# The Hartley layer of a spectral kernel takes re minus im in place of re and im

**Trace summary.** One profiled execution on the slowest core, in us unless ns is written; L12 is line 12 of the kernel. 1 busy time (PEld: TensorE's weight loads), 2 busy tenths in 40 slices (PEclk: granted clock), 3 DMA queues, 4 the chain that ended last, 5 costly groups with the idle time before them and its releaser, 6 DMA issues.

```text
span 5548.8 us, 124179 instructions
## 1 busy us (share of the span) xinstructions
PE 5363.2 (97%) x45904; PEld 2997.9 (54%) x45904; DVE 3267.0 (59%) x5517; ACT 1745.2 (31%) x3448; POOL 2862.3 (52%) x2310
## 2 busy tenths in 40 slices
PE   6999999999999999999999999999999999999999
PEld 4464464645647456474564745647455474554745
DVE  5565656656566565665656556565565655656556
ACT  2242332423324233242332423324233242332423
POOL 3826628265282753817537174371744727447173
PEclk9999999999999999999999999999999999999999
DMA  4022040220402204021040210303113030120401
GB/s 104 5 52 51 1 102 2 52 51 1 102 2 52 51 1 102 2 60 43 9 95 2 70 33 19 85 2 79 25 27 76 2 90 13 38 66 1 98 6 46
DMA packets 569937, 238.39 MB, mean 43 GB/s; under 512 B 561008, under 2 KB 563056, under 8 KB 569328
## 3 DMA queue, kind: packets, MB, share of 16 engines
q1 hardware_dynamic: 569328, 230.07, 17.5%
HBM read 129.36 MB, written 100.66 MB: 41 GB/s over the span
## 4 chain that ended last, share of the span: by engine, by line
PE 96%; DVE 2%; issue 1%; ACT 1%; DMA 0%; SPq 0%; POOL 0%; DVEq 0%; ACTq 0%; POOLq 0%
PE bank L492 56%; PE bank L468 6%; PE bank L678 6%; PE bank L483 4%; PE bank L613 4%; PE bank L692 3%; PE bank L690 3%; PE bank L667 3%; PE bank L607 2%; PE bank L605 2%; PE bank L606 2%; PE bank L485 2%; DVE S L769 1%; DVE S L767 1%; ACT O L727 0%
## 5 line engine op out<-in xcount | busy, mean ns | idle before, releaser
L492 PE MATMUL bank<-S,M 64*64 64x512 f32 (+1 forms) x15552 | 1830.2, 555 | 59.8 <-DVE S L769 30.4
L492 PE MATMUL bank<-O,M 64*64 64x512 f32 (+1 forms) x15552 | 1826.9, 556 | 1.6
L767 DVE SCALAR_TENSOR_TENSOR S<-bank,prm,S 128x512 f32<-128x512 f32 x1152 | 858.0, 745 | 1349.0 <-PE bank L492 1349.0
L727 ACT ACTIVATE O<-bank,prm 128x512 f32<-128x512 f32 (+1 forms) x1296 | 803.2, 650 | 2307.9 <-PE bank L492 2269.4
L492 PEld LDWEIGHTS bank<-S,M 64*64 64x64 f32 x15552 | 736.0, 133 | 1030.1 <-issue 1006.1
L492 PEld LDWEIGHTS bank<-O,M 64*64 64x64 f32 x15552 | 740.0, 133 | 827.3 <-issue 808.6
L429 POOL TENSOR_SCALAR S<-S,prm 128x1024 f32<-128x1024 f32 (+1 forms) x432 | 1132.0, 2620 | 0.5
L421 POOL TENSOR_TENSOR mark<-const 1x1 f32<-1x1 f32 x576 | 107.1, 186 | 1611.7 <-PE bank L492 1332.8
L769 DVE SCALAR_TENSOR_TENSOR S<-bank,prm,S 128x512 f32<-128x512 f32 x1152 | 864.9, 751 | 40.6
L432 POOL TENSOR_SCALAR S<-S,prm 128x512 f32<-128x512 f32 x384 | 596.7, 1554 | 0.0
L395 POOL TENSOR_TENSOR w_in<-w_in,const 128x768 f32<-128x768 f32 x16 | 23.5, 1467 | 990.6 <-DMA par_in<-par 990.6
(11 more groups left out here) (69 smaller groups left out, 4928.8 us busy)
## 6 DMA issues: line engine op xcount, KB each, us to landing
T<-x SPq DMA_DIRECT2D x68, 768.0 KB, 8.9
T<-x SPq DMA_DIRECT2D x34, 1536.0 KB, 14.0
out<-ring_own SPq DMA_DIRECT2D x256, 192.0 KB, 3.1
out<-O SPq DMA_DIRECT2D x240, 192.0 KB, 3.0
w_in<-w SPq DMA_DIRECT2D x48, 384.0 KB, 2.9
hw_in<-hw SPq DMA_DIRECT2D x16, 144.0 KB, 2.6
out<-O SPq DMA_DIRECT2D x16, 144.0 KB, 2.2
const<-consts SPq DMA_DIRECT2D x1, 889.0 KB, 11.4
```

What stands on the lines that cost most here:

```text
L492: return mm(o[c * NB:(c + 1) * NB, 0:n], m[r * NB:(r + 1) * NB, col:col + NB], v[r * NB:(r + 1) * NB], start=start, stop=stop)
L727: act.activation(O1[s % 2][0:rows, t, 0:n], mix_bank(t)[0:rows, 0:n], ACT.Relu, bias=bias).then_inc(o1_ready, 1)
L767: dve.scalar_tensor_tensor(v, y, q[0:rows, hi:hi + 1], v, ALU.max, ALU.add).then_inc(upper_added, 1)
```

**Starting point.**

- time, median of 3 (lowest to highest): 5550.69 us (5549.49 to 5551.19)
- the profiled execution: its time, its span: 5550.65 us, 5548.8 us
- TensorE matmul busy: 5363.2 us, 97% of the span
- VectorE busy: 3267.0 us, 59%
- GpSimd busy: 2862.3 us, 52%
- ScalarE busy: 1745.2 us, 31%
- granted TensorE clock: 0.997 of full speed
- DMA: 43 GB/s on average
- chain of waits that ended last: TensorE 96%, VectorE 2%, issue 1%, ScalarE 1%

**Task.**

```python
# layers 0 to 2
xh = jnp.fft.rfft2(x, axes=(1, 2)).reshape(B, H, Wf, 8, 96)
o1r = relu(ein(xr, w1[0]) - ein(xi, w1[1]) + b1[0])
o1i = relu(ein(xi, w1[0]) + ein(xr, w1[1]) + b1[1])
o2r = ein(o1r, w2[0]) - ein(o1i, w2[1]) + b2[0]
o2i = ein(o1i, w2[0]) + ein(o1r, w2[1]) + b2[1]
out = irfft2(softshrink(o2r) + 1j * softshrink(o2i)) + x
# layer 3 (Hartley)
f = jnp.fft.fft2(x, axes=(1, 2), norm='ortho')
Xh = (f.real - f.imag)[:, :, :Wf].reshape(B, H, Wf, 8, 96)
o1 = relu(ein(Xh, w1[0]) + b1[0])
o2 = ein(o1, w2[0]) + b2[0]
y = ifft2(softshrink(o2)).real + x
```

**Change tried.** In the Hartley layer the first product was h1 times re less h1 times im, in four products: two over SA (re and 32 channels of im, by HM_A) and two over the halves of SB (by HM_B). Now transfers copy im's rows from SA and SB to partitions 0 to 95 of one of three buffers that lie in ring_own (the buffer of output rows), GpSimd subtracts them from re, and two products over 96 partitions are left. The re bias of the Hartley layer goes from GpSimd to ScalarE, which adds it after the subtraction; VectorE waits for it there. GpSimd forms the first two differences during the last complex steps (AHEAD) and starts to fold the next unit's rows at step 7 and not 9 (FOLD_AT). The loops of all engines but SyncE are written out for eight units and not for the two images.

```diff
-FOLD_AT = 9
+FOLD_AT = 7
+AHEAD = 2
+UNROLL = 8
...
+        DIFFS = 3
+        diff = [ring_own[0:CB, i * 8 * P:(i + 1) * 8 * P].rearrange("p (k s) -> p k s", s=P) for i in range(DIFFS)]
...
                 sp.wait_ge(w_ready, (u + 1) * NLAYER)
                 sp.wait_ge(hw_ready, u + 1)
+                sp.nop(nofuse=True)
+                for r in range(4, RING):
+                    sp.wait_ge(stored[r], u * STORES[r] + 1)
+                    sp.nop(nofuse=True)
+                for i, (p, n) in enumerate(GROUPS):
+                    if i == EDGES:
+                        sp.wait_ge(edge_done, u * (NLAYER + 1) + NLAYER)
+                    else:
+                        sp.wait_ge(mlp_taken, u * N_TILE + first_tile(N_COMPLEX - N_G + i + 1))
+                    sp.nop(nofuse=True)
+                    if i >= DIFFS:
+                        sp.wait_ge(mix_done, u * N_TILE + first_tile(N_COMPLEX + i - DIFFS + 1))
+                    im, b = diff[i % DIFFS], part_b(i)
+                    sp.dma_start(im[0:P - CB, 0:2 * n, :], SA[CB:P, p:p + 2 * n, :]).then_inc(im_moved[i % DIFFS], 16)
+                    sp.dma_start(im[P - CB:CB, 0:n, :], b[0:NB]).then_inc(im_moved[i % DIFFS], 16)
+                    sp.dma_start(im[P - CB:CB, n:2 * n, :], b[NB:P]).then_inc(im_moved[i % DIFFS], 16)
...
+            def take_difference(u, i):
+                p, n = GROUPS[i]
+                pool.wait_ge(im_moved[i % DIFFS], u * (48 * N_G // DIFFS) + 48 * (i // DIFFS + 1))
+                v = diff[i % DIFFS][:, 0:2 * n, :]
+                pool.tensor_tensor(v, SA[0:CB, p:p + 2 * n, :], v, ALU.subtract).then_inc(diff_ready, 1)
...
-            with pool.Fori(0, n_blk) as block_of:
-                for image in range(n_img):
-                    u = Unit(block_of, image, n_img)
+            with pool.Fori(0, n_unit // UNROLL) as turn:
+                for i_unit in range(UNROLL):
+                    u = Unit(turn, i_unit)
                     scale_weights(u, 0)
                     place_weights(u, 0)
-                    for s in range(N_STEP):
+                    for s in range(N_COMPLEX):
                         layer, i = divmod(s, N_G)
                         add_bias(u, s)
+                        if s + AHEAD >= N_COMPLEX:
+                            take_difference(u, s + AHEAD - N_COMPLEX)
                         if 0 <= s - FOLD_AT < NCHUNK:
                             fold(pool, s - FOLD_AT, u + 1)
...
+                    for i in range(AHEAD, N_G):
+                        take_difference(u, i)
                     pool.wait_ge(mlp_taken, u * N_TILE + N_TILE)
...
-                if layer == 0:
+                if s >= N_COMPLEX:
+                    pe.wait_ge(diff_ready, u * N_G + (g + 1))
+                elif layer == 0:
...
             def hartley_mix(s):
                 g = s % N_G
-                lo, up, vb = lower(g), upper(g), part_b(g)
-                n = GROUPS[g][1] * P
-                o_l, o_u = mix_bank(0)[0:CB, 0:n], mix_bank(1)[0:CB, 0:n]
-                mm(o_l, HM[:, HM_A], lo, start=True, stop=False)
-                mm(o_u, HM[:, HM_A], up, start=True, stop=False)
-                mm(o_l, HM[0:NB, HM_B], vb[0:NB], start=False, stop=True).then_inc(mix_done, 1)
-                mm(o_u, HM[NB:P, HM_B], vb[NB:P], start=False, stop=True).then_inc(mix_done, 1)
+                n = GROUPS[g][1]
+                for i in range(2):
+                    mm(mix_bank(i)[0:CB, 0:n * P], HM[0:CB, HM_1], diff[g % DIFFS][:, i * n:(i + 1) * n, :], start=True,
+                       stop=True).then_inc(mix_done, 1)
...
+            def add_re_bias(u, g):
+                p, n = GROUPS[g]
+                act.wait_ge(diff_ready, u * N_G + (g + 1))
+                v, col = SA[0:CB, p:p + 2 * n, :], 4 if g == EDGES else 3
+                act.activation(v, v, ACT.Identity, bias=hprm[0:CB, col:col + 1]).then_inc(re_bias_added, 1)
...
                         else:
                             act.wait_ge(hw_ready, u * 1 + 1)
+                            add_re_bias(u, 0)
...
                         act.activation(O1[s % 2][0:rows, t, 0:n], mix_bank(t)[0:rows, 0:n], ACT.Relu,
                                        bias=bias).then_inc(o1_ready, 1)
+                    if N_COMPLEX <= s < N_STEP - 1:
+                        add_re_bias(u, g + 1)
...
-                    dve.wait_ge(bias_added, u * N_STEP + (s + 1))
+                    if s < N_COMPLEX:
+                        dve.wait_ge(bias_added, u * N_COMPLEX + (s + 1))
+                    else:
+                        dve.wait_ge(re_bias_added, u * N_G + (g + 1))
```

More of the change, by code:

```diff
@@ L27 @@
 W_COLS = 384
-HM_A, HM_B, HM_2 = slice(0, CB), slice(CB, 2 * CB), slice(2 * CB, 3 * CB)
+HM_1, HM_2 = slice(0, CB), slice(CB, 2 * CB)
 PAR_COLS, HPAR_COLS = 9, 5
 CONST_SHAPES = [("dft_w", P), ("dft_h", P), ("idft_h", P), ("idft_w_sum", P), ("idft_w_diff", P), ("identity", P),
-                ("edge_a", CB), ("edge_lower", CB), ("edge_upper", CB), ("sign", W_COLS), ("hartley_sign", 3 * CB),
+                ("edge_a", CB), ("edge_lower", CB), ("edge_upper", CB), ("sign", W_COLS), ("hartley_gain", 2 * CB),
                 ("par_mul0", PAR_COLS), ("par_add0", PAR_COLS), ("par_mul", PAR_COLS), ("par_add", PAR_COLS),
@@ L56, with __init__ @@
 DRAINED = 3
-FOLD_AT = 9
+FOLD_AT = 7
+AHEAD = 2
 PREPARE_AT = (4, 6)
+UNROLL = 8
 class Unit:
-    def __init__(self, block, image, n_img):
-        self.block, self.image, self.n_img = block, image, n_img
+    def __init__(self, turn, i):
+        self.turn, self.i = turn, i
     def __add__(self, n):
-        return Unit(self.block, self.image + n, self.n_img)
+        return Unit(self.turn, self.i + n)
     def __mul__(self, n):
-        return self.block * (self.n_img * n) + self.image * n
+        return self.turn * (UNROLL * n) + self.i * n
     def __rmul__(self, n):
@@ L176, in constants @@
     m["sign"] = sign
[L177 to L181, removed]
+    m["hartley_gain"] = np.tile(np.repeat([1 / ORTHO, HARTLEY_GAIN], CB), (P, 1))
     re_rows = (np.arange(P) < CB).astype(float)
@@ L231, in spectral_layers @@
         E = sb("E", [P, 3, P])
-        mark = sb("mark", [1, N_STEP])
+        mark = sb("mark", [1, N_COMPLEX])
         w_in = sb("w_in", [P, 2, W_COLS])
         par_in = sb("par_in", [P, PAR_COLS])
-        hw_in = sb("hw_in", [P, 3 * CB])
+        hw_in = sb("hw_in", [P, 2 * CB])
         hpar_in = sb("hpar_in", [P, HPAR_COLS])
@@ L239, in spectral_layers @@
         prm = [sb(f"prm{i}", [P, PAR_COLS]) for i in range(2)]
-        HM = sb("HM", [P, 3 * CB])
+        HM = sb("HM", [P, 2 * CB])
         hprm = sb("hprm", [P, HPAR_COLS])
@@ L255, in spectral_layers @@
         mlp_done, mlp_taken = sem("mlp_done"), sem("mlp_taken")
-        bias_added = sem("bias_added")
+        bias_added, re_bias_added = sem("bias_added"), sem("re_bias_added")
+        im_moved, diff_ready = [sem(f"im_moved{i}") for i in range(DIFFS)], sem("diff_ready")
         upper_added = sem("upper_added")
@@ L410, in prepare_hartley @@
                 pool.wait_ge(hweights_loaded, (u + 1) * 32)
-                pool.tensor_tensor(HM[:, :], hw_in[:, :], mat["hartley_sign"], ALU.mult)
+                pool.tensor_tensor(HM[:, :], hw_in[:, :], mat["hartley_gain"], ALU.mult)
                 pool.tensor_tensor(hpar_in[:, :], hpar_in[:, :], mat["hpar_mul"], ALU.mult).then_inc(hw_scaled, 1)
@@ L421, in add_bias @@
                 pool.tensor_tensor(mark[:, s:s + 1], const[0:1, 0:1], const[0:1, 0:1], ALU.add)
[L422 to L430, removed]
+                q = prm[s // N_G % 2]
+                col_a = 8 if g == EDGES else 6
+                v = SA[:, p:p + 2 * n, :]
+                last = pool.tensor_scalar(v, v, q[:, col_a:col_a + 1], None, ALU.add)
+                if g != EDGES:
                     v = part_b(g)
@@ L696, in _ @@
             pe.wait_ge(zeros_set, 2)
-            with pe.Fori(0, n_blk) as block_of:
-                for image in range(n_img):
-                    u = Unit(block_of, image, n_img)
+            with pe.Fori(0, n_unit // UNROLL) as turn:
+                for i_unit in range(UNROLL):
+                    u = Unit(turn, i_unit)
                     forward(u)
@@ L728, in layers @@
                                        bias=bias).then_inc(o1_ready, 1)
-            with act.Fori(0, n_blk) as block_of:
-                for image in range(n_img):
-                    u = Unit(block_of, image, n_img)
+                    if N_COMPLEX <= s < N_STEP - 1:
+                        add_re_bias(u, g + 1)
+            with act.Fori(0, n_unit // UNROLL) as turn:
+                for i_unit in range(UNROLL):
+                    u = Unit(turn, i_unit)
                     for j in range(N_A):
@@ L825, in _ @@
                 fold(dve, k, 0, shared=True)
-            with dve.Fori(0, n_blk) as block_of:
-                for image in range(n_img):
-                    u = Unit(block_of, image, n_img)
```

(8 more changed lines are left out.)

**Forecast.** The prediction took TensorE to bound the kernel at 97% of the span. Its terms, 5551 - 158 - 21 + 8, gave 5380 us; it stated 5378 us, range 5350 to 5420, with 0.94 for faster by over 0.2%.

**After the run.** Change in run time: -3.6%.

The changed kernel takes 5351.57 us (5350.94 to 5352.17), against 5550.84 us of the kernel before measured beside it: a ratio of 0.9643, with a 95% interval of 0.9629 to 0.9657. It is 199 us faster. The profiled execution has a span of 5349.0 us, 199.8 us less than before.

A forecast was written before the change was run, and what follows sets the result against it.

The forecast's parts named there:

- 158 us for the products: Last (Hartley) layer on TensorE: a step falls from 4.64 to about 3.5 us, saving 9.9 us per unit in 16 units.
- 8 us for late differences: Across the edge group, transfer and subtraction have only some 6 us of room: 0.5 us per unit allowed as cost.
- 21 us for the loop: Unrolling removes six of seven turns of the loop, at each of which TensorE sat idle 3.5 us.
- wait for ScalarE behind it: TensorE's wait behind the short edge group of the last layer: perhaps 0.3 us per unit saved.
- The strongest way to the other side: Transfers land after 9 to 10 us, buffer returns set the step, units lose 12 us: about 5,570 us; slower has 0.04.
- The earlier folds: The folds that GpSimd starts two steps earlier were said to have room; no time was given for them.

**Why the prediction was right.**

The forecast was 5378 us, within 5350 to 5420 us; the kernel takes 5351.57 us. The direction and the mechanism hold. The time lies only 1.6 us above the low end, since all three terms that were off (158 us for the products, 8 us for late differences, 21 us for the loop) erred the same way, 28 us together; that it is still inside the range is luck. (The forecast's own terms add up to 5380 us and not 5378.)

The main cause of the 199 us: TensorE sets the Hartley step, and it has less to do there. A step of a full group takes 3.44 us and not 4.64 us, the stage 33.76 us and not 44.19 us in each of 16 units, 167 us. The remaining 33 us come from six turns of the loop that are gone. Each part made alone shows it: against 5549.72 us of the kernel before in the same rounds, the loop written out, and nothing else, took 5518.69 us; the changed kernel with a loop over two units took 5384.35 us.

- **The products taken away.** The forecast gave 158 us; it is 167 us. A step saves 1.20 us, not 1.15. The pair of products over the two halves of the rows took 0.60 + 0.42 us, and also made the second product behind it 0.17 us longer (1.89 against 1.72 us in the kernel without the pair). The kernel before shows this too: its last eight instructions of the second product, four behind a pair and four behind their own kind, took 3.60 us, 1.89 + 1.71. The 0.17 us is about one weight load, which takes 0.16 us. In the rows below, from the kernel before, PEld is a weight load, L606 a product over all rows, L607 one half of the pair and L613 the second product. The load of the pair (302.74 us) and the load behind the pair (303.78 us) start less than 0.1 us before the product ahead ends (302.82 and 303.84 us), while a load between two products over all rows starts together with the product ahead (301.80 us). Eight steps of 1.20 us, 0.4 us for the edge group and 0.4 us less wait for ScalarE behind it (13.2 us fell to 6.0 us in 16 units, where 0.3 us per unit was forecast) make the 10.4 us per unit.

```profile
301.80 1.02 PE L606 MATMUL bank<-S,HM 128*96 128x512 f32 x2
301.80 0.16 PEld L606 LDWEIGHTS bank<-S,HM 128*96 128x96 f32 x1 [0.27 <-issue]
302.74 0.16 PEld L607 LDWEIGHTS bank<-S,HM 64*96 64x96 f32 x1 [0.78 <-issue]
...
303.25 0.59 PE L607 MATMUL bank<-S,HM 64*96 64x512 f32 x1
303.78 0.24 PEld L613 LDWEIGHTS bank<-O,HM 96*96 96x96 f32 x2 [0.79 <-issue]
```

The Trainium skill, in "TensorE: Matmul & The Clock Gate", Part 3, "The mechanism", says that weight loads overlap running products only when their row groups differ, though it also has loads into a background weight buffer pulled ahead. The trace does not agree with the first: loads over the same 96 rows start inside the product ahead, 0.43 us apart, and so does the load where 128 rows follow 96 (300.61 us, in a product that ends at 301.10 us), but not those where the products change from all rows to halves or back. Here the measurement decides.

- **The work that was moved.** The forecast allowed 8 us, at the edge group, for transfers and subtraction that come too late. TensorE waited 1.3 us for them in all. The kernel before without the pair, and with no transfer and no subtraction in its place, takes 5381.34 us, against 5384.35 us with them; most of the 3 us lies in the forward transform. The subtraction takes 2.36 us (2.7 were estimated), and the step of 3.44 us holds it, ScalarE's two ReLUs of 0.68 us with the bias of 1.14 us, and VectorE's four adds. VectorE has the least room: it is busy for 30.09 of the stage's 33.76 us. The forecast had 6.3 us of transfer and subtraction across the edge group, in some 6 us of room. In the first unit it took 6.1 us from the end of the product that frees the buffer (298.60 us) to the end of the subtraction (304.7 us). The product that needs it starts at 305.05 us, and ScalarE holds it until then, for 0.43 us, so TensorE is already idle when the subtraction ends. The forecast's room was about right; a wait that was there anyway covers what it lacked.

```profile
302.35 4.68 POOL L455 TENSOR_TENSOR ring_own<-S,ring_own 96x1024 f32<-96x1024 f32 x2 [1.12 <-DMA ring_own<-S]
...
305.05 1.93 PE L632 MATMUL bank<-ring_own,HM 96*96 96x512 f32 x4 [0.43 <-ACT O L759]
```

- **The strongest way to the other side.** It was that three buffers return only every 12 us and so set the step, at about 5,570 us in all. A transfer landed in 2.4 us (median), and in the first unit a subtraction started 3.7 us after the product that frees its buffer, not 9 to 10 us, and with three buffers the return does not set the step. Its price did not follow either: 12 us for three groups is 4 us a step, about 0.5 us more than forecast in each of eight steps, and not 12 us a unit. With two buffers the return does set the step, and the kernel takes 5492.04 us, 140 us more. So the danger was real, and the third buffer is what keeps it away. Of that price 73.6 us is waiting and 58 us was lost to half the clock behind the waits; the other 10 us are not explained by a run.
- **The loop.** The forecast gave 21 us, the idle time of six turns at 3.5 us. This is the term that was mis-sized most: the six turns cost 32.6 us in all. The 11.5 us that were missed are slow products behind the idle time: after the first 3.44 us without a product the granted clock averaged 0.55 over the next 6.8 us, so near its lower level of 1.2 GHz, and over the whole kernel the first products of the forward transform took 361.2 us instead of 349.7. The Trainium skill says in the same page, "HAM oscillation — how this bites in real kernels", that an idle TensorE falls back to half its clock and starts the next burst slow; the trace agrees, with 0.55 behind 3.44 us of idle time, but only behind six of the seven turns: behind one of 3.43 us the clock stayed at 1.00.
- **The earlier folds.** They were not run alone. TensorE waits for folded rows only once, at the start, in both kernels (38.9 and 38.8 us), so no time is seen to hang on them.

With the measured terms the sum is 5551 - 167 - 33 = 5351 us.

Open: why a turn of the loop leaves TensorE without instructions for 3.5 us was not tried, nor which of the four engines' loops it needs.

**What to carry to other kernels.**

When one engine is the chain almost without gaps, do not price a removed instruction by its own duration alone: compare its neighbour with the same work elsewhere in the chain (here 1.89 us behind the pair and 1.71 us elsewhere), for what it slowed comes back with it. Work moved to idle engines cost nothing here because each of them, and each buffer's round through transfer and subtraction, fits the new and shorter step; count the buffers for the shortest stretch (here the edge group), since one too few cost 140 us of the 199. An idle time of TensorE can cost more than its length, because the clock may fall behind it, so a removed wait of 2 to 4 us may be worth more than the profile's wait row says: 32.6 us here where the row says 21.1.

**What the runs showed of the hardware.**

- A wait of 2.35 us before TensorE was enough for the slower clock (mean 0.62 in the 3.0 us behind it). In the kernel with two buffers, 80.9 us of waits before the Hartley layer's first product, nearly all in 49 waits of at most 3.1 us for a difference, came with 116.1 us at 1.2 GHz. An idle time does not always bring it: of seven of 3.4 to 3.8 us at the turns of the kernel before, one was followed by none.
- At a turn of the loop TensorE is idle for 3.5 us (24.8 us for seven), with two units in the body or with eight: the one turn left after writing out eight units took 3.7 to 3.9 us.
- A pair of products over the two halves of the rows exposes about one weight load (0.16 us) at either side: 0.60 us where the pass behind it takes 0.42 us, and 1.89 us for the second product behind it, which takes 1.72 us in the kernel without the pair.
- GpSimd subtracts two fp32 tiles of 96x1024 in 2.36 us, but adds a bias to one in 2.83 us: in these kernels the operation with two tensors was the faster one.
